# Empty visits moved from the end to the front of a pass, with a last part of three tiles

**Profiler page.** How to read it: one execution, slowest core, us unless ns; L and a number is a source line. 1 busy time by engine, 2 the same in 40 slices (tenths; PEclk the granted TensorE clock), 3 DMA queues, 4 the chain that set the end, 5 groups by cost and what they waited for, 6 DMA issues and landing times.

```text
span 4263.8 us, 69672 instructions
## 1 busy us (share of the span) xinstructions
PE 2275.7 (53%) x13063; PEld 1988.0 (47%) x13064; DVE 2392.4 (56%) x7549; ACT 1497.4 (35%) x3247; POOL 2997.7 (70%) x3146
## 2 busy tenths in 40 slices
PE   3555555555455655555545555555554444444444
PEld 2455555555455555555545545454543333433434
DVE  6766665666565666566656567666764223332323
ACT  1444444445343444344534355544552000000000
POOL 6777777774577777777367777777743777777775
PEclk6998877788787788788878789887987555555656
DMA  4222222221122222222122232323221112222211
GB/s 101 55 56 60 56 60 56 60 57 39 42 56 57 60 56 60 56 60 56 32 50 56 56 83 56 82 56 83 56 56 37 53 52 56 53 56 53 56 52 42
DMA packets 124096, 243.20 MB, mean 57 GB/s; under 512 B 51710, under 2 KB 69739, under 8 KB 123956
## 3 DMA queue, kind: packets, MB, share of 16 engines
q0 software_dynamic: 100352, 216.56, 21.6%
q10 hardware_dynamic: 22908, 24.00, 1.8%
q1 hardware_dynamic: 696, 1.20, 0.1%
HBM read 221.59 MB, written 19.97 MB: 57 GB/s over the span
## 4 chain that ended last, share of the span: by engine, by line
POOL 56%; issue 23%; DMA 5%; DVE 5%; DVEq 4%; PE 4%; ACT 2%; SPq 1%; POOLq 0%; ACTq 0%
POOL ring L334 56%; DMA ring<-xtab,idx_gat 3%; ACT h_fm L406 1%; DMA ring<-gtab,idx_rel 1%; DVEq L909 1%; PE bank L584 1%; SPq L295 1%; PE bank L654 1%; DVE nmax_q L901 1%; DMA gtab<-gmsg 1%; DVE bank L877 0%; DVE acc L894 0%; PE bank L572 0%; DVE lmask L884 0%; PE bank L578 0%
## 5 line engine op out<-in xcount | busy, mean ns | idle before, releaser
L334 POOL DMA_INDIRECT ring<-xtab,idx_gat x2352 | 2234.8, 950 | 880.3 <-issue 656.5
L572 PE MATMUL bank<-ident,lmask 128*128 128x128 f32 x2592 | 502.7, 325 | 1216.7 <-DVE lmask L884 1197.5
L334 POOL DMA_INDIRECT ring<-gtab,idx_rel x784 | 744.5, 950 | 339.0 <-issue 225.5
L572 PEld LDWEIGHTS bank<-ident,lmask 128*128 128x128 f32 x2592 | 321.7, 160 | 1359.6 <-DVE lmask L884 1335.1
L426 ACT COPY pe_w<-bank 128x512 f32<-128x512 f32 x648 | 379.9, 586 | 1497.0 <-PE bank L578 1496.9
L584 PE MATMUL bank<-ring,pe_w 128*128 x5184 | 851.7, 318 | 13.9 <-DVE acc L894 8.0
L584 PEld LDWEIGHTS bank<-ring,pe_w 128*128 128x128 f32 x5184 | 798.2, 235 | 20.0 <-issue 19.7
L584 PE MATMUL bank<-ring,lmask 128*128 x1728 | 417.7, 420 | 551.9 <-DVE lmask L1079 551.7
L584 PEld LDWEIGHTS bank<-ring,lmask 128*128 128x128 f32 x1728 | 361.4, 309 | 608.6 <-issue 607.2
L884 DVE TENSOR_TENSOR lmask<-ring,bank 128x512 f32<-128x512 f32 x648 | 445.7, 688 | 145.2 <-issue 145.2
L894 DVE SCALAR_TENSOR_TENSOR acc<-acc,fade,bank 64x129 f32 x1296 | 447.7, 345 | 123.3 <-PE bank L584 112.1
(11 more groups left out here) (142 smaller groups left out, 1079.7 us busy)
## 6 DMA issues: line engine op xcount, KB each, us to landing
ring<-xtab,idx_gat POOLq DMA_INDIRECT x2352
gtab<-gmsg ACTq DMA_DIRECT2D x25, 512.0 KB, 2.8
ring<-gtab,idx_rel POOLq DMA_INDIRECT x784
xtab<-stage ACTq DMA_DIRECT2D x9, 411.0 KB, 4.5
x_nm<-in_x_dram ACTq DMA_DIRECT2D x2, 768.0 KB, 6.1
out_dram<-x_nm ACTq DMA_DIRECT2D x3, 384.0 KB
xtab<-stage ACTq DMA_DIRECT2D x3, 342.5 KB, 3.8
wr_sb<-in_L_gnn_W_dram ACTq DMA_DIRECT2D x1, 512.0 KB, 7.7
```

Of the source, the lines that this page charges most:

```text
L334: pool.indirect_dma_start(ring[:, g % RING, j, 0:width], None, table, bass.IndirectOffsetOnAxis(idx[:, g, j:j + 1], 0)).then_inc(s_row[g % ...
L572: last = pe.transpose(ps_scores[b][:, j * P:(j + 1) * P], lmask[:, b, j, :], ident[:])
```

**Timings so far.**

- median of 3 runs: 4268.51 us (4263.0 to 4268.6)
- profiled execution: 4265.9 us, its span 4263.8 us
- busy share: GpSimd (POOL) 70%, VectorE (DVE) 56%, TensorE (PE) 53%, ScalarE (ACT) 35%
- chain that ended last: POOL 56%, issue 23%, DMA 5%, DVE 5%, DVEq 4%, PE 4%, ACT 2%
- attention visits: 648 score masks (L884), 216 in each of three passes
- relational visits: 432 match operations (L1079), two to a visit, 216 visits
- gathers: 3136 indirect DMAs (L334), 950 ns each on POOL

**Task.**

```python
def gat_layer(h, src, dst, Ws, Wd, a_s, a_d, bias):      # three times
    xs, xd = (h @ Ws).reshape(N, 4, 32), (h @ Wd).reshape(N, 4, 32)
    e = leaky_relu(sum(xs * a_s, -1)[src] + sum(xd * a_d, -1)[dst], 0.2)
    ex = exp(e - segment_max(e, dst)[dst])
    alpha = ex / (segment_sum(ex, dst)[dst] + 1e-16)
    return segment_sum(xs[src] * alpha[:, :, None], dst).reshape(N, 128) + bias

def rel_layer(h, W, bias, gate_w, gate_b, loop_w, src, dst, rel):   # once
    msg = einsum('ni,rio->rno', h, W)[rel, src] + bias[rel]
    gate = sigmoid(sum(msg * gate_w[rel], -1) + gate_b[rel])
    return relu(segment_sum(msg * gate[:, None], dst) + h @ loop_w)

x = layernorm(x + gat_layers(x));  x = layernorm(x + rel_layer(x))
```

**Change tried.** Every pass gets its visits without members ahead of the real ones: the numbers of the visits are shifted by `ahead`, the difference between the visit count rounded up to whole bodies and the real count; a number below the first real visit gets group 0 and the window `Q_NONE`, which no node has. The ends of the parts and the visit after which each group's slot is free are shifted in the same way. The parts are 6, 6, 5, 5, 3 tiles in place of 6, 6, 6, 5, 2. The four-visit pipeline and the rule of two bodies behind the fourth part's end are as before.

```diff
@@ -42,6 +42,7 @@
 LAG_SUM = 3
 LAG_ADD = 4
 PAD_DST = (N + W - 1) // W * W - 1
+Q_NONE = NQ - 3
 RING = 14
 ITS = G // RING
 LAG_FREE = 10
@@ -52,7 +53,7 @@
 GBUF = 2
 
 
-PART_TILES = (6, 6, 6, 5, 2)
+PART_TILES = (6, 6, 5, 5, 3)
 PARTS = len(PART_TILES)
 T_AT = tuple(sum(PART_TILES[:m]) for m in range(PARTS + 1))
 W_AT = tuple(t * H for t in T_AT)
@@ -66,7 +67,7 @@
 BODIES = (G * (N // W + 1) + Q - 1) // Q + 8
 PAGES = (BODIES + P - 1) // P
 VMAX = PAGES * PAGE
-assert RING * ITS == G and LAG_ADD + Q + 1 <= ROW_Q and T_AT[PARTS] == NT and PAD_DST // W + 2 < NW
+assert RING * ITS == G and LAG_ADD + Q + 1 <= ROW_Q and T_AT[PARTS] == NT and PAD_DST < S * Q_NONE
 assert (G - 1) * GE + 160 == E and all(n * (D + H) <= 512 for _, n in GROUPS)
 
 
@@ -128,6 +129,10 @@
         vtab = sb("vtab", [P, PAGES * ROW_Q], I32)
         vnum = sb("vnum", [P, ROW_Q])
         vsum = sb("vsum", [P, J])
+        ahead_i = sb("ahead_i", [P, 1], I32)
+        ahead = sb("ahead", [P, 1])
+        top = sb("top", [P, 1])
+        vclip = sb("vclip", [P, J])
         mm = sb("mm", [P, 4])
         mmi = sb("mmi", [P, 4], I32)
         lo_cnt = sb("lo_cnt", [P, 4])
@@ -316,7 +321,7 @@
             pool.wait_ge(s_const, 1)
             pool.affine_select(ident[:], ident[:], [[-1, P]], ALU.not_equal, 1.0, base=0,
                                channel_multiplier=1).then_inc(s_const, 1)
-            pool.iota(vnum[:], [[2, ROW_Q]], base=-2 * LAG_ADD, channel_multiplier=2 * Q,
+            pool.iota(vnum[:], [[2, ROW_Q]], base=Q_NONE - 2 * LAG_ADD, channel_multiplier=2 * Q,
                       allow_small_or_imprecise_dtypes=True).then_inc(s_const, 1)
             by_window = node_q[:].rearrange("p (w q n) -> p q w n", q=2, n=W)
             pool.iota(by_window[:, 0], [[W, NW], [1, W]], base=0, channel_multiplier=0,
@@ -780,12 +785,20 @@
             dve.drain()
             dve.memset(step_k.rearrange("p (i k) -> p i k", k=RING)[:, :, 0:1], 256.0 - 65536.0 * (RING - 1))
             dve.drain()
-            dve.memset(step_k[:, 0:1], 0.0)
+            dve.memset(step_k[:, 0:1], -float(Q_NONE))
             dve.wait_ge(s_set, n_set + 1)
             low, cnt = (ps[4 + n_set % 4][:, k * G:(k + 1) * G] for k in range(2))
             dve.tensor_tensor_scan(incl, ones_g, cnt, 0.0, ALU.mult, ALU.add)
             dve.drain()
             dve.tensor_tensor(off, incl, cnt, ALU.subtract)
+
+            dve.drain()
+            total = incl[:, G - 1:G]
+            dve.tensor_scalar(ahead_i[:], total, 2.0 * Q - 1.0, None, ALU.add)
+            dve.drain()
+            dve.tensor_single_scalar(ahead_i[:], ahead_i[:], Q.bit_length(), ALU.arith_shift_right)
+            dve.drain()
+            dve.scalar_tensor_tensor(ahead[:], ahead_i[:], 2.0 * Q, total, ALU.mult, ALU.subtract)
 
 
             before = vge[0:1]
@@ -804,9 +817,9 @@
             dve.drain()
             dve.tensor_reduce(ends_f[:, 0:PARTS - 1], last, AX, ALU.max)
             dve.tensor_scalar(ends_f[:, PARTS - 1:PARTS], incl[0:1, G - 1:G], -2.0 * LAG_ADD, None, ALU.add)
-            dve.tensor_scalar(incl_i[:], incl[0:1, :], 0.5, None, ALU.mult)
-            dve.drain()
-            dve.tensor_scalar(ends_f[:], ends_f[:], 2.0 * (LAG_ADD + Q - 1), None, ALU.add)
+            dve.tensor_scalar(incl_i[:], incl[0:1, :], ahead[0:1], 0.5, ALU.add, ALU.mult)
+            dve.drain()
+            dve.tensor_scalar(ends_f[:], ends_f[:], ahead[0:1], 2.0 * (LAG_ADD + Q - 1), ALU.add, ALU.add)
             dve.drain()
             dve.tensor_copy(ctl[:, 0:PARTS], ends_f[:])
             dve.drain()
@@ -827,7 +840,6 @@
             dve.tensor_single_scalar(ctl[:, 7:8], ctl[:, 4:5], P - 1, ALU.add)
             dve.drain()
             dve.tensor_single_scalar(ctl[:, 6:7], ctl[:, 5:6], -Q, ALU.add)
-            dve.tensor_copy(incl_i[:, G - 1:G], ctl[:, 5:6])
             dve.tensor_single_scalar(ctl[:, 7:8], ctl[:, 7:8], P.bit_length() - 1,
                                      ALU.arith_shift_right).then_inc(s_pages, 1)
 
@@ -837,6 +849,9 @@
             dve.tensor_tensor(step_k[:, 1:G], step_k[:, 1:G], gap[:, 0:G - 1], ALU.subtract)
             dve.tensor_tensor(step_k[:, 0:1], step_k[:, 0:1], vsum[:, 0:1], ALU.add)
             dve.wait_ge(s_const, 5)
+            dve.tensor_scalar(vnum[:], vnum[:], ahead[:], None, ALU.subtract)
+            dve.tensor_scalar(off, off, float(Q_NONE), None, ALU.add)
+            dve.tensor_scalar(top[:], total, float(Q_NONE), None, ALU.add)
             dve.tensor_reduce(eye_w[:].rearrange("p (u n) -> p u n", u=2),
                               ident[:].rearrange("p (u h n) -> p u n h", u=2, h=H), AX, ALU.add)
             dve.drain()
@@ -851,10 +866,10 @@
                     dve.drain()
                     dve.tensor_tensor(vwt, vge, step_k.unsqueeze(1).to_broadcast([P, J, G]), ALU.mult)
                     dve.drain()
+                    dve.tensor_scalar(vclip[:], num, float(Q_NONE), top[:], ALU.max, ALU.min)
                     dve.tensor_reduce(vsum[:], vwt, AX, ALU.add)
                     dve.drain()
-                    dve.scalar_tensor_tensor(vtab[:, bass.ds(b * ROW_Q + q, J)], num, incl[:, G - 1:G], vsum[:],
-                                             ALU.min, ALU.add)
+                    dve.tensor_tensor(vtab[:, bass.ds(b * ROW_Q + q, J)], vclip[:], vsum[:], ALU.add)
                 dve.drain()
                 dve.tensor_scalar(vnum[:], vnum[:], 2.0 * PAGE, None, ALU.add)
                 dve.drain()
```

**Outcome.** The edit saved 1.3% of the run time.

The changed kernel takes 4209.6 us (median; 4208.3 to 4209.9) against 4266.1 us before: ratio 0.9867, 95% interval 0.985 to 0.9884. It is faster by 57 us, or 1.3%, about half of the forecast 110, and outside the forecast range.

What follows compares the result with a forecast made beforehand. The prediction took GpSimd's gathers, 1.25 us apart, to bound the passes, with the change acting at their ends. It took 115 - 5 = 110 us off 4268.5 and predicted 4158 us, range 4125 to 4190.

Steps and rivals of the forecast that it cites:

- The ends: At the pass ends, where GpSimd idles with nothing left to gather: savings of 36, 34, 33 and 19 us, or 122.
- the count of the real visits: Nine visits after the pass 4 wait at 4228.98 read as empty: 207 real visits, 26 bodies, one empty visit in front.
- the predicted 3.6 us: Cost of one visit at the end of the first pass, 18.17/5; nine visits are worth 33 us.
- The prediction's other way out: Last three tiles hold under 20 visits: 27 bodies, eight empty at the end, about 4270 us; chances 0.08 same, 0.05 slower.
- The predicted third tile: A third tile in each pass's last part gives back 2.5 us, 7 in the relational part.
- The prediction's extra saving: Earlier fourth part also hides waiting on rows: ends may save 36, 34, 33, 19 us, not about 31, 31, 26, 19.
- The start of pass 1: Front visit and longer code table cost 5 us in the first pass, where the ring is full early.

**Why the prediction was right in kind and wrong in size.**

**Main cause of the outcome.** A visit takes one group of 512 edges and one window of 32 targets, and eight visits make a loop body. Each pass has 209 real visits in 216 places, so seven are empty. Before, these seven ran behind the last real visit, after the gathering had ended; the change puts them ahead of the first. Passes 2, 3 and 4 became 24.2, 21.6 and 10.0 us shorter, but pass 1 only 1.8: what its end gained, 71.0 - 44.4 = 26.6 us in which GpSimd no longer stands idle, its start lost again in one wait of 26.2 us on the full ring of 14 slots that GpSimd gathers into. With the new cut (a last part of three tiles in place of two) alone and the empty visits left at the end the kernel took 0.9989 of the time before, with both 0.9867; so the move of the visits, under this cut, is worth 0.9867 / 0.9989 = 0.988. The old cut with the visits in front made it slower, 1.0102, because a 28th body of eight empty visits was then added at the end.

**The ends: mechanism right, count wrong.** The step that failed is the count of the real visits. The prediction took the match operation that waited at 4228.98 us in pass 4 for the one of the last rows, called the nine visits behind it empty, and drew from that 207 real visits, 26 bodies and one empty visit in front. There were 209, 27 and seven. GpSimd's timeline before shows that its gathers were not over at that time:

```profile
4228.61 0.95 POOL L334 DMA_INDIRECT ring<-gtab,idx_rel  x1 [0.30 <-issue]
4229.86 0.94 POOL L334 DMA_INDIRECT ring<-gtab,idx_rel  x1 [0.31 <-issue]
4231.11 0.95 POOL L334 DMA_INDIRECT ring<-gtab,idx_rel  x1 [0.30 <-issue]
```

The last rows were issued at 4231.11, so the wait at 4228.98 was for the group before. The visit of the last group is the match at 4236.01. It shows no wait for rows: between it and the match before, the chain of waits has VectorE's sequencer 2.37 us at loading the next body's codes (L242, from 4232.45 us, so to 4234.82). The chain has the rows of the gather at 4226.11 us landing 2.52 us after its start; by an estimate from that, the last rows are there at 4233.6, before the load is through. It is the first match of the last body, so the 209th visit of 216. Two runs fit that it is the last real one: in the changed kernel, where all seven empty visits are in front, a single match, the last of all, comes after the last rows have landed; and the run that left the last visit out of each pass had 208.

```profile
4230.82 0.76 DVE L1079 TENSOR_TENSOR lmask<-dst_e,node_q 128x256 f32 x2 [0.16 <-issue]
...
4236.01 0.76 DVE L1079 TENSOR_TENSOR lmask<-dst_e,node_q 128x256 f32 x2 [0.17 <-issue]
...
4237.93 0.76 DVE L1079 TENSOR_TENSOR lmask<-dst_e,node_q 128x256 f32 x2 [0.16 <-issue]
```

From 4237.93 to 4249.34 there are seven matches, the empty ones. A gather's row on GpSimd also ends well before its rows are there: in the last pass after the change the last gather starts at 4184.43 us, the chain of waits gives 3.72 us to its landing, and the last match starts at 4188.50. The Trainium skill says the same (Perfetto Trace Analysis, DMA Instruction — SWDGE (GPSIMD)): the profiled end of such a DMA is the end of writing descriptors, not of moving data; this trace agrees, as the row lasts 1.19 us and the rows land 2.53 us after its end.

Seven visits at the predicted 3.6 us are 25 us, and the idle stretches before passes 2 and 3 fell by 26.6 and 24.4. The bodies stayed 27, not 26: 209 visits round up to 216. The prediction's other way out also had 27 bodies, but for another reason and with eight empty visits at the end; there are none. The predicted third tile, 2.5 us in the attention parts and 7 in the relational one, measured 2.2 us (14.6 to 16.8 from the last add to the next gather) and 6.5 (23.9 to 30.4). In pass 4 the end moved from 31.7 to 20.7 us behind GpSimd's last gather. The prediction's extra saving, up to 5, 3 and 7 us in the first three passes for waiting that the earlier fourth part would hide, came in part: with the new cut alone the time from the last gather to the last add fell from 56.3, 54.2 and 75.5 us to 52.6, 50.6 and 75.3, and the third tile took most of the first two back.

How much hangs on the count is seen in the run that left one visit out of each pass: it had 208 visits in 26 bodies, as many as the prediction had counted, and took 4155.6 us, 106 under the 4261.9 of the kernel before, measured beside it, where 110 was forecast. None of its visits stood in front and it did not wait for the last rows, so it is not the forecast kernel, and how close it comes is in part chance.

**The start of pass 1: put at 5 us, measured at 25.** The prediction named the place, a ring that is full early in pass 1, but put 5 us on it, for one visit in front and a longer code table. The wait alone measured 26.2 us, for seven visits, and pass 1 up to its last gather became 25 us longer. In pass 1 of the changed kernel the gathering starts at 37.95 us and the first mask at 88.76; by then 51 of the 70 us that 14 groups of four gathers at 1.25 us take are used up. The first group's slot comes free only after the eighth visit, the first real one, and in the changed kernel GpSimd stops at 110.5 us and goes on at 136.7. Within that stretch VectorE also folds the gate weights between the first two bodies, 116.86 to 122.22 us, which stands ahead of that visit's sum; how much of the 26 us would go if that work stood elsewhere wasn't tried. With no empty visit in front the wait was at most 1.2 us; with fifteen it was 56.3 us, 3.8 us for each visit above seven. At that price the one visit in front that was predicted is an estimated 4 us, so 5 us would have been near for it; what failed here too is the count. The added setup is not the cause, since it was there in the run without empty visits as well.

**Why passes 2 to 4 lose next to nothing at their starts.** There the visits start with the gathering and the ring is empty. In pass 2 after the change the first step of the masks reads:

```profile
2127.36 0.30 DVE L892 TENSOR_TENSOR bank<-dst_e,node_q 128x128 f32 x1 [6.67 <-SPq L297]
...
2128.49 0.29 DVE L892 TENSOR_TENSOR bank<-dst_e,node_q 128x128 f32 x1
...
2131.50 0.30 DVE L892 TENSOR_TENSOR bank<-dst_e,node_q 128x128 f32 x1
```

and before:

```profile
2153.29 0.30 DVE L877 TENSOR_TENSOR bank<-dst_e,node_q 128x128 f32 x1 [7.13 <-SPq L292]
...
2158.26 0.30 DVE L877 TENSOR_TENSOR bank<-dst_e,node_q 128x128 f32 x1 [3.75 <-SPq L292]
...
2163.33 0.30 DVE L877 TENSOR_TENSOR bank<-dst_e,node_q 128x128 f32 x1 [2.87 <-SPq L292]
```

Before, the second and third visit waited for rows, about 5 us a group; after, the first empty visits run on group 0 in that time, 1 to 3 us apart, while the next groups land. From the first to the last gather passes 2, 3 and 4 took 981.8, 1001.9 and 984.1 us before, 980.4, 995.6 and 982.7 with the new cut alone, and 982.1, 998.6 and 985.2 after. So seven cost at most about 3 us a pass there, and it is not shown that this is more than scatter. Fifteen cost one wait of under 8 us each in passes 2 and 3.

**The sum.** The prediction took 115 us for the ends, less 5 for the start of pass 1: 110. In the spans the end of pass 1 and passes 2 to 4 gave 26.6, 24.2, 21.6 and 10.0, together 82, and the rest of pass 1 took 25 back: 57. Of the 53 us between the two, 115 - 82 = 33 are the ends, and nine visits read for seven account for as much: nine were priced at 33 us in each of the first three passes and 20.4 in the fourth, 119 together, while the seven measured 25.2, 23.1, 24.6 and 13.6, together 86.5. (That is the changed kernel against the new cut alone, by the idle stretches before passes 2, 3 and 4, and in pass 4 by the time from the last gather to the end, 34.3 and 20.7 us.) The other 25 - 5 = 20 are the visits in front of pass 1, seven in place of one.

**What to carry to other kernels.**

Work that must run but brings nothing belongs where its engine waits anyway. For a consumer behind a bounded ring that is the start of a pass while the ring is still filling, not the end, and not a start at which the producer is already a ring ahead: there, in this kernel, every further visit delayed the first free slot by its full length, 3.8 us. Before counting what stands behind "the last wait", check in the producer's own timeline that it had issued its last transfer by then. A rounding rule (bodies of eight, two bodies behind a part) can eat a change of position; count the instructions of the loop, before and after, to see whether the trip count moved.
